# Gate columns between the two channel halves, and reciprocals in two column parts, in a mixer and expert layer on Trainium2

**Profiler page.** The page is one execution under the profiler, slowest core; times in us unless marked ns, Lnnn a source line. Parts: engine busy times, 40 slices in busy tenths (PEclk is TensorE's granted clock), DMA queues, the critical chain, the costliest instruction groups (busy, mean ns, idle before and its releaser), DMA issues. The chain is left out here.

```text
span 6056.5 us, 99062 instructions
## 1 busy us (share of the span) xinstructions
PE 5385.6 (89%) x33380; PEld 4450.0 (73%) x33380; DVE 3539.1 (58%) x5687; ACT 2850.2 (47%) x4642; POOL 2429.5 (40%) x1947
## 2 busy tenths in 40 slices
PE   6978898998998999899899899978999999999975
PEld 4766776776676777677677667767888888888864
DVE  4446556555655655655665565555666666666652
ACT  2333343433433444343344344436666677666642
POOL 2332442433433244243343333423555655555650
PEclk8999999999999999999999999988999999999987
DMA  5863333324423323332432432424444544444329
GB/s 165 243 197 102 124 108 120 117 82 148 138 82 129 125 91 135 112 124 94 125 127 71 140 128 80 134 75 140 151 154 155 161 152 153 152 156 140 116 93 404
DMA packets 481568, 824.31 MB, mean 136 GB/s; under 512 B 53181, under 2 KB 342022, under 8 KB 479104
## 3 DMA queue, kind: packets, MB, share of 16 engines
q1 hardware_dynamic: 424064, 698.98, 35.7%
q0 software_dynamic: 39680, 86.67, 4.4%
q10 hardware_dynamic: 17408, 33.56, 1.4%
HBM read 510.92 MB, written 331.11 MB: 139 GB/s over the span
## 5 line engine op out<-in xcount | busy, mean ns | idle before, releaser
L568 POOL TENSOR_TENSOR toep<-dwt,pwt 128x512 f32<-128x512 f32 x512 | 689.2, 1353 | 983.8 <-PE V L723 954.5
L1427 PE MATMUL H<-rowt,w 128*128 128x512 f32 x3408 | 839.0, 403 | 54.0 <-ACT hid L1496 45.6
L1439 PE MATMUL Y<-w,hid 128*128 128x256 f32 x6816 | 820.0, 280 | 0.0
L1427 PEld LDWEIGHTS H<-rowt,w 128*128 128x128 f32 x3408 | 645.0, 192 | 225.3 <-ACT hid L1496 67.0
L1439 PEld LDWEIGHTS Y<-w,hid 128*128 128x128 f32 x6816 | 807.5, 188 | 0.1
L668 PE MATMUL G<-xn,wq 128*128 128x512 f32 x1536 | 691.9, 606 | 33.9 <-DVE grid L1087 13.5
L723 PE MATMUL V<-conv_hi_a,toep_hi_a 128*128 128x256 f32 x2048 | 622.0, 304 | 88.0 <-issue 88.0
L723 PE MATMUL V<-conv_in,toep_hi_a 128*128 128x256 f32 x2048 | 596.6, 291 | 0.0
L668 PEld LDWEIGHTS G<-xn,wq 128*128 128x128 f32 x1536 | 290.0, 194 | 389.5 <-issue 332.8
L723 PEld LDWEIGHTS V<-conv_hi_a,toep_hi_a 128*128 128x128 f32 x2048 | 396.2, 193 | 119.5 <-issue 118.9
L1386 POOL TENSOR_TENSOR res<-res,val 128x1024 f32<-128x1024 f32 x71 | 301.9, 4252 | 373.5 <-DVE val L1532 371.9
(11 more groups left out here) (206 smaller groups left out, 11703.3 us busy)
## 6 DMA issues: line engine op xcount, KB each, us to landing
spill<-grid SPq DMA_DIRECT2D x192, 578.0 KB, 2.8
conv_in<-spill SPq DMA_DIRECT2D x384, 289.0 KB, 4.1
w1s<-in_w SPq DMA_DIRECT2D x71, 1024.0 KB
w2s<-in_w SPq DMA_DIRECT2D x71, 1024.0 KB, 5.9
xt<-in_x SPq DMA_DIRECT2D x128, 512.0 KB, 3.8
slots<-q SPq DMA_DIRECT2D x81, 536.0 KB, 10.6
rows<-slots SPq DMA_DIRECT2D x71, 536.0 KB, 3.6
q_rows<-qe SPq DMA_DIRECT2D x128, 256.0 KB, 2.8
```

What stands on the lines that cost most here:

```text
L568: nc.gpsimd.tensor_tensor(matrices(n // 2)[0][:, n % 2, :, :].rearrange("p q (c s) -> p q c s", c=8), dwt[:, t_ % 2, g, :].rearrange("p (q ...
L1427: last = mm(Hb[f % 4][:, :], w1[par][hw][:, k, 128 * f:128 * f + 128], rowt[par][hx][:, k, :], start=k + hw + hx == 0, stop=k + hw == 2)
L1439: last = mm(Yb[i][:, 256 * (j % 2):256 * (j % 2) + 256], hid[par][hh][:, f, 128 * j:128 * j + 128], w2[par][hw][:, f, :], start=f + hh + h ...
```

**Timings so far.**

- time, median of 3 runs: 6046.86 us (6040.7 to 6049.77)
- the profiled execution: 6058.37 us, span 6056.5 us
- granted TensorE clock, mean: 0.956 of full speed
- TensorE matmul (PE) busy: 5385.6 us, 89%
- TensorE weight load (PEld) busy: 4450.0 us, 73%
- VectorE (DVE) busy: 3539.1 us, 58%
- ScalarE (ACT) busy: 2850.2 us, 47%
- GpSimd (POOL) busy: 2429.5 us, 40%

**Computes.**

```python
x = x + conv_ref(ln_c(x), ...)         # relu linear attention; 1x1 projection; batch norm
t = to_tokens(x)
t = t + ffn_ref(ln_t(t), gate_w, ...)  # logits = ln_t(t) @ gate_w + gate_b; argmax; one expert per token
```

**Patch.** The gate columns move from columns 256 to 263 of a block to columns 128 to 135, between the two halves of the channels. Each half of the input block then needs one product of 136 columns, identity and gate columns side by side, and the product of 8 columns is gone. The block is still 264 columns. `y1` gets rows of 272 elements, seen as two halves of 136, so its channels are no longer contiguous: moments, normalised rows and the store take two runs of 128 from each row. The reciprocal of 512 columns of denominators is made as two of 256, the first in the step that had the whole one, the second, with the split in two parts that follows it, one step later; for the first pair of tiles both are made at once.

```diff
@@ image()
-    ph["recip"](0)
+    for half in range(2):
+        ph["recip"](0, half)
     for s in range(NT + 3):
         ...
-        if s % 2 == 0 and s + 2 < NT:
-            ph["recip"](s // 2 + 1)
+        if s // 2 * 2 + 2 < NT:
+            ph["recip"](s // 2 + 1, s % 2)
@@ mixer_and_dispatch()
+HALF = 128 + NE
-        gated, gated_id = [gx[:, 0:NE], gx[:, NE + 128:NE + 128 + NE]], gx[:, NE:NE + 128 + NE]
+        gated, gated_id = [gx[:, NE + 128:NE + 128 + NE], gx[:, 0:NE]], [gx[:, NE:NE + HALF], gx[:, 0:HALF]]
-        y1 = [cif[:, i * 4 * YW:(i + 1) * 4 * YW].rearrange("p (j d) -> p j d", j=4) for i in range(2)]
+        y1 = [cif[:, i * 8 * HALF:(i + 1) * 8 * HALF].rearrange("p (j d) -> p j d", j=4) for i in range(2)]
+        y1c = [a.rearrange("p j (k d) -> p j k d", k=KC)[:, :, :, 0:128] for a in y1]
@@ sync engine, store of a tile
-                        sp.dma_start(D["y1"][bass.ds(b * NTOK + u * TILE, TILE), :].rearrange("(p j) d -> p j d", j=4),
-                                     y1[u % 2][:, :, 0:CH]).then_inc(y1_out[u % 2], 16)
+                        sp.dma_start(D["y1"][bass.ds(b * NTOK + u * TILE, TILE), :]
+                                     .rearrange("(p j) (k d) -> p j k d", j=4, k=KC),
+                                     y1c[u % 2]).then_inc(y1_out[u % 2], 16)
@@ tensor engine, proj()
-                        mm(o[:, 0:128], xb[:, 0, rows], ident, start=False, stop=False)
-                        mm(o[:, CH:YW], xb[:, 0, rows], gated[0], start=False, stop=False)
-                        mm(o[:, 128:YW], xb[:, 1, rows], gated_id, start=False, stop=True).then_inc(done, 1)
+                        mm(o[:, 0:HALF], xb[:, 0, rows], gated_id[0], start=False, stop=False)
+                        mm(o[:, 128:YW], xb[:, 1, rows], gated_id[1], start=False, stop=True).then_inc(done, 1)
@@ scalar engine, rows() and proj()
-                        last = A(tn[s % 4][:, j, 0:CH], y1[s % 2][:, j, 0:CH], ACT.Identity, bias=st[:, j, 15:16],
+                        last = A(tn[s % 4][:, j, 0:CH].rearrange("p (k d) -> p k d", k=KC), y1c[s % 2][:, j, :, :], ACT.Identity, bias=st[:, j, 15:16],
-                        A(y1[s % 2][:, j, :], o[:, 0:YW], ACT.Copy).then_inc(done, 1)
+                        A(y1[s % 2][:, j, 0:YW], o[:, 0:YW], ACT.Copy).then_inc(done, 1)
@@ vector engine, recip() and moments()
-                def recip(r):
-                    dve.wait_ge(den_out, b * (NT // 2) + r + 1)
-                    link(V.reciprocal(den[r % 2], den[r % 2]))
+                def recip(r, half):
+                    part = den[r % 2][:, 256 * half:256 * half + 256]
+                    if half == 0:
+                        dve.wait_ge(den_out, b * (NT // 2) + r + 1)
+                        V.reciprocal(part, part)
+                        return
+                    link(V.reciprocal(part, part))
                     link(V.tensor_copy(rec[r % 2][:, 0, :], den[r % 2]))
                     V.tensor_tensor(rec[r % 2][:, 1, :], den[r % 2], rec[r % 2][:, 0, :], ALU.subtract).then_inc(rec_done, 1)
-                        ins = V.bn_stats(st[:, j, 0:6], y1[s % 2][:, j, 0:CH])
+                        ins = V.bn_stats(st[:, j, 0:6], y1c[s % 2][:, j, :, :])
```

More of the change, by code:

```diff
@@ L279, in mixer_and_dispatch @@
         cif = late[:, :]
-        y1 = [cif[:, i * 4 * YW:(i + 1) * 4 * YW].rearrange("p (j d) -> p j d", j=4) for i in range(2)]
-        ao = [a.rearrange("p (c n) -> p c n", c=4) for a in (cif[:, 8 * YW:8 * YW + 2048], kt[:, 2048:4096])]
+        y1 = [cif[:, i * 8 * HALF:(i + 1) * 8 * HALF].rearrange("p (j d) -> p j d", j=4) for i in range(2)]
+        y1c = [a.rearrange("p j (k d) -> p j k d", k=KC)[:, :, :, 0:128] for a in y1]
+        ao = [a.rearrange("p (c n) -> p c n", c=4) for a in (cif[:, 16 * HALF:16 * HALF + 2048], kt[:, 2048:4096])]
         both = [dwt[:, 0, 8 * i:8 * i + 8, :].rearrange("p g c -> p (g c)") for i in range(2)]
@@ L397, in _ @@
         def _(sp):
-            loads = [(con[:, :], D["con"]), (wq[:, :, :, :], D["wq"]), (wp[:, :, 0:CH], D["wp"]), (pwt[:, :, :, :], D["pw"]),
+            loads = [(con[:, :], D["con"]), (wq[:, :, :, :], D["wq"]), *[(wp[:, :, HALF * k:HALF * k + 128], D["wp"][:, :, 128 * k:128 * k + 128]) for k in range(KC)], (pwt[:, :, :, :], D["pw"]),
                      (gate[:, :, :], D["gate_w"]), (gate_b[:, :], D["gate_b"].to_broadcast([128, NE]))]
@@ L625, in _ @@
                     last = nc.tensor.transpose(Gb[1 + c // 2][:, 256 * (c % 2) + 128 * k:256 * (c % 2) + 128 * k + 128],
-                                               wp[:, c, 128 * k:128 * k + 128], ident)
+                                               wp[:, c, HALF * k:HALF * k + 128], ident)
             last.then_inc(wp_turned, 1)
@@ L1036, in _ @@
             V.tensor_tensor(bias[:, :], bnc[:, 1, :], bnc[:, 2, :], ALU.subtract).then_inc(setup, 1)
-            V.tensor_tensor(wp[:, :, 0:CH], wp[:, :, 0:CH], bnr[:, 0:1, :].to_broadcast([128, 4, CH]), ALU.mult).then_inc(wp_set, 1)
+            for k in range(KC):
+                half = wp[:, :, HALF * k:HALF * k + 128]
+                ins = V.tensor_tensor(half, half, bnr[:, 0:1, 128 * k:128 * k + 128].to_broadcast([128, 4, 128]), ALU.mult)
+            ins.then_inc(wp_set, 1)
             V.tensor_copy(carry[:, :], c_["carry0"]).then_inc(setup, 1)
@@ L1047, in _ @@
             dve.wait_ge(wp_gated, 1)
-            V.tensor_copy(wp[:, :, CH:YW], Gb[0][:, 16:16 + 4 * NE].rearrange("p (c e) -> p c e", c=4)).then_inc(wp_set, 1)
+            V.tensor_copy(wp[:, :, 128:HALF], Gb[0][:, 16:16 + 4 * NE].rearrange("p (c e) -> p c e", c=4)).then_inc(wp_set, 1)
             dve.wait_ge(setup, 11)
@@ L1176, in logit @@
                     over4 = lambda a: a.rearrange("p (o e) -> p o e", o=1).to_broadcast([128, 4, NE])
-                    V.tensor_tensor(lg, y1[s % 2][:, :, CH:YW], st[:, :, 14:15].to_broadcast([128, 4, NE]), ALU.mult)\
+                    V.tensor_tensor(lg, y1[s % 2][:, :, 128:HALF], st[:, :, 14:15].to_broadcast([128, 4, NE]), ALU.mult)\
                         .then_inc(logit_out, 1)
@@ L1671, in _ @@
                     ins.then_inc(zt_k[s][1], 1)
-W_IN = 16 * 10
+W_IN = 16 * 11
 LINKS = NT * 14 + NT // 2 * 2
```

**Outcome.** Change in run time: -1.2%.

The changed kernel takes 5972.97 us (median of 4 runs, 5964.11 to 5976.05) against 6045.8 us before (median of 4 runs): a ratio of 0.988, 95% interval 0.9858 to 0.9902.

A forecast was written before the change was run, and what follows sets the result against it. The prediction took TensorE to set the pace in each image's tail. It summed 32 us for the removed product and 5 us for the moved reciprocals to 37 us, so 6047 - 37 = 6010 us, range 5994 to 6026.

The forecast's parts named there:

- The product was mis-sized: Tail of each image, TensorE: removing the 8-column product saves 0.126 us a block, 32 us over 256 blocks.
- The reciprocal was mis-sized: TensorE's waits after VectorE's reciprocal steps: 0.22 us saved for each of 24 moved reciprocals, 5 us.
- a whole reciprocal would hold the saving back: Steps with the 3.35 us reciprocal: VectorE is full there and, without the move, would hold the saving back; no separate size.
- TensorE sets the pace at the end of an image: Tail of each image: TensorE's products follow one another, and it waits 0.66 to 0.88 us a tile for VectorE.
- the strided moments, rows and copy cost nothing: Moments, rows and copy have the same number of elements in two runs, counted as nothing.
- the store would not slow the kernel: Store with runs half as long, ahead of an input load: no cost counted; strongest opposite case adds 68 us, giving 6078 us.

**Why the prediction was right in its direction and half as large as the result.**

The main cause of the result is the removed product: putting a third product of 8 columns back into the changed kernel, alone, brought the time from 5973 to 6028 us, 55 of the 73 us (47 us with the product cut at another column, which is the same within the noise). Making the reciprocal in two parts did the rest: alone it saved 25 us.

**The product was mis-sized: 32 us forecast, 55 us measured.** This is the step that failed first. The prediction took the distance from the start of the 8-column product to the start of the next, 0.14 us, as its price, less a little for the 8 columns that go elsewhere. What counts is the distance from block to block, and that fell from 2.46 to 2.25 us. In the kernel before, the timeline of PEld shows why one distance inside a block misleads:

```profile
555.75 0.41 PEld L800 LDWEIGHTS T<-con,xb 128*128 128x128 f32 x2
556.08 0.30 PEld L801 LDWEIGHTS T<-gx,xb 128*128 128x128 f32 x2
556.31 0.30 PEld L802 LDWEIGHTS T<-gx,xb 128*128 128x128 f32 x2
556.54 0.97 PEld L799 LDWEIGHTS T<-att_w,late 128*128 128x128 f32 x5
```

In the changed kernel:

```profile
547.15 0.41 PEld L804 LDWEIGHTS T<-gx,xb 128*128 128x128 f32 x2
547.49 0.31 PEld L805 LDWEIGHTS T<-gx,xb 128*128 128x128 f32 x2
547.72 0.30 PEld L803 LDWEIGHTS T<-att_w,late 128*128 128x128 f32 x2
```

Each product loads its 128 by 128 weights twice. Behind the loads of the first product here the next loads begin 0.33 or 0.34 us later, behind those of the others 0.23 us later, whether the product has 8 columns or 136. From the first of these loads to the next block's it was 0.79 us and is 0.57: 0.22 us less, nearly the 0.21 us that the block lost. An early matmul of few columns lets the following one start early, but that one is then spread out by its own loads: in the kernel before the 136-column product held the time until the next block for 0.31 to 0.32 us, in the changed one for 0.23. The prediction counted that time to the product that stays, although it went with the one that was removed. Cutting the product of 136 columns into 64 and 72 instead of 128 and 8 gave the same 2.46 us a block, so at these widths the price is that of one more product and not of its columns. That the weight load is what sets it is an argument from the rows above and not shown; no run changed the load alone.

The Trainium skill (TensorE: Matmul & The Clock Gate, section LDWEIGHTS) puts the load at the weights' columns divided by 1.2, in ns, which is an estimated 107 ns for 128 columns. The trace is near it: 0.23 us for two loads is 0.115 us each. Its section Back-to-back issue gap says that load and matmul together set the spacing, and gives about 81 ns a matmul at 128 columns; the 0.115 us measured here are more.

**The reciprocal was mis-sized: 5 us forecast, 25 us measured alone.** The prediction compared two waits of TensorE at the reciprocals' spread, 0.88 us in a step with a whole reciprocal and 0.66 us in one without, and took the difference of 0.22 us as the price of each of 24 reciprocals. An image ends with eight tiles, 0 to 7. Between tile 3 and tile 4, where it had looked, that was half of the price: with nothing but the reciprocal in parts this distance fell from 16.66 to 16.23 us. Between tile 1 and tile 2, where it had not looked, the price was 1.69 us, 16.22 to 14.53. Of these, 0.67 us were again a wait of TensorE for VectorE at the spread. The larger part, 0.84 us, ran over a third engine: VectorE made the tile's moments behind the 3.35 us reciprocal; ScalarE's square root waited for them, 3.98 us; and behind the root in ScalarE's queue stood the copies of two blocks and the biased input of the next tile, for which TensorE waited. With the reciprocal in parts that wait of ScalarE was 1.12 us. Summed over the eight images, the stretches at the end of each image, from the transposes of the folded projection to the last counting product, fell from 1602.4 to 1577.7 us in the profiled executions, 24.7 us, where the medians fell by 25.

**That a whole reciprocal would hold the saving back was right in place, and its size is open.** With two products but the whole reciprocal nothing at all was saved from tile 1 to 2 and from tile 3 to 4 (16.23 and 16.66 us, as before), an estimated 12 us in seven images. That kernel took 6013 us, 35 us saved and not 55, but its image ends were 54 us shorter in the profiled execution, and the part of the program behind the last of them, which this change does not touch, took 2000.9 us against 1975.5 to 1981.3 with the other kernels. No run shows why. The two halves of the change are worth 35 and 25 us alone and 73 together by the medians. The 13 us between the sum and the whole are not clear of the noise, since the intervals of the first two alone are 27 to 50 and 19 to 41 us.

**That TensorE sets the pace at the end of an image was right for most tiles**, whose distances fell by the full 0.85 to 0.87 us. It was wrong from tile 1 to 2 and from tile 3 to 4, where VectorE's long reciprocal did, in part directly and in part over ScalarE's queue.

**That the strided moments, rows and copy cost nothing, and that the store would not slow the kernel, was right.** The store landed after 3.4 us instead of 3.2, and the changed kernel with a third product put back, which keeps the new layout, has the same distances from tile to tile as the old layout with the reciprocal in parts, to 0.01 us.

**What to carry to other kernels.**

Price a product that you remove by the distance from group to group over the whole repeated block, and not by the distance from its own start to the next start: a short product gives its neighbour time that the neighbour then uses up. A long instruction on an engine that is only half busy can still set the pace: follow what is queued behind the instruction that waits for it, on every engine down to the one that is full. Where one half of a change shortens the pacing engine and the other half takes a long instruction off a waiting path, try them together: the distance from tile 1 to tile 2 lost nothing with the product removed alone, 1.69 us with the reciprocal in parts alone, and 2.54 us with both.

**What the runs showed of the hardware.**

Three float32 products with 128 by 128 weights took 0.68 us from the first one's start to the next block's, with 128, 8 and 136 columns (558.43 to 559.11) as with 64, 72 and 136 (518.08 to 518.76), and two with 136 columns took 0.47 us (547.37 to 547.84): 0.23 us a product, whatever its columns at these widths. At 264 columns width did count: the eight matmuls of four products took 1.78 us (545.59 to 547.37), 0.445 us a product.

VectorE's reciprocal of 512 float32 columns took 3.35 us and one of 256 columns 1.74 us, about 6.5 ns a column, while a product of two tensors with 512 columns took 0.69 us. Cut in two it costs 0.13 us more in all.
